# A fused four-block layer kernel: one split moved up, two row transfers with semaphores of their own, row numbers computed later

## The chip, the cores and the metric

The kernel runs on one core of one Trainium2 chip. The metric is the device time of one execution in microseconds (us), the median of the runs taken. One core has five engines that matter here: TensorE (PE, matmul; its weight loads are shown as PEld), VectorE (DVE), ScalarE (ACT), GpSimd (POOL) and SyncE (SP), which here issues most DMAs.

## The reference, cut to what matters

Four residual blocks follow each other on `x` of shape 8 x 128 x 512, all in float32. Block 0 is paged attention and an int8 product; it ends in

```python
weight_fp = weight_int8.astype(x.dtype) * scale[:, None]
out = jnp.einsum('bsd,od->bso', x, weight_fp) + bias
```

Block 1 is `hidden @ W.T + b + (hidden @ (2*mask-1)) * coeff`, with a 512 x 512 mask of its own for each of the 8 batch items, and then `x @ kernel + bias` with a LoRA pair picked by a one-hot `gate` and a shared LoRA pair. Block 2 is one of 8 adapters for each batch item, and then a mixture of 8 experts of which each row uses the best two:

```python
gate_logits = jnp.einsum('bsh,he->bse', x, gate_w)
top_vals, top_idx = jax.lax.top_k(gate_logits, TOP_K)
expert_out = jnp.einsum('bsh,eho->bseo', x, expert_w)
out = jnp.einsum('bseo,bse->bso', expert_out, w_e)
```

Block 3 is a gated feed-forward layer 512 -> 1376 -> 512 with LoRA parts on gate, up and down, whose rows are picked by `lora_indices` (rank 16), and then a base product with four small routed LoRA experts. After each block the result is added to `x`.

## The kernel before, in words

The program (`program`) has three layers with a barrier between them: `attention` (paged attention), `middle` (the int8 product and block 1) and `tail` (blocks 2 and 3). Every engine has its own instruction list, written out by hand, and every dependence is a semaphore wait. Products with float32 accuracy are made of three passes: each operand is split into a high part (a float32r copy by ScalarE, helper `hi`) and a low part (original minus high, by VectorE, helper `lo`), and `PARTS` lists high-high, high-low, low-high. So before nearly each product stand a ScalarE copy and a VectorE subtraction, and the order of these on the two engines sets when TensorE can go on. Helpers hide the place: all `hi` copies of `middle` have line L974, all its `lo` subtractions L1041, and in `tail` L1551 and L1732.

**middle.** 24 items: three phases (`ph` 0 the int8 product, 1 mask and sign product, 2 the product with LoRA) of eight batch items `b`. For item `i` TensorE transposes item `i + 2` (`turn`, L881), ScalarE and VectorE split it (`turned`), and TensorE multiplies (L944 in phase 0). It waits for `dve_t >= i + 1` and `dve_ev >= i - 1`, that is for the split and for the eviction of the item two before. In phase 0 VectorE multiplies the bank by the scale row (`rows[:, 0, :]`, L1072) and adds it to `xs` (L1075), to which GpSimd has added the bias row (`rows[:, 1, :]`, L845) in eight adds. SyncE issues two integer weight halves, then eight small transfers (four rows, coefficients, adapter numbers, the shared A and B matrices), all counted by one semaphore `small_land`, with the gate table between the first two, and then the large ones. VectorE builds `pick_raw` from the gate table (four multiplications, L1052), ScalarE copies it to `pick[:, 0]`, and VectorE subtracts for `pick[:, 1]`. `pick` is used by `effective_a` (L907, 48 products after item 5), which also needs the LoRA A matrix, transposed after item 3 (`turn_a`, L898) and split by both engines (`a_nat`). L805, L802 and L807 are SyncE's first issues.

**tail.** First eight adapter products (`adapted`, L1323): `weights(k)` splits adapter `k`'s weights on ScalarE and VectorE into `we[:, k % 2]`, two deep. Inside VectorE's list for `b == 3` stands `rows_of` (L1762 to L1774), thirteen instructions on tiles of 1 to 8 columns, nearly each waiting for the one before; they compute `idx`, the numbers of the LoRA rows. GpSimd waits for `idx_ready` and for `g_t` (the gate logits transposed out of the same tile) before it gathers all LoRA rows into `g` (L1297). Then come 8 experts x 8 batch items (`product`, L1372), one PSUM bank for each batch item; VectorE collects each bank with its routing weight (`gather`, L1810), and TensorE needs `e_acc` for a bank before it uses it for the next expert. `turn_a` of this stage (L1382) transposes `g`'s A rows after product (1, 0). In expert 7 the sums `xs` are transposed back and split (`to_x`), `lora_in` (L1411) computes the LoRA inputs for the two halves of the batch, and `lora_t` masks and splits them. The feed-forward part runs over 2 halves x 11 chunks: `gate_up` (L1457, L1464) needs the chunk's split weights (`gu_lo`), `silu` (L1667) frees its bank, `times`, `product_lo` and `down` (L1484, L1478) follow. `split_gu(m)` splits the gate and up weights of chunk `m`. `ahead_of(k)` names the chunk that is split while chunk `k` is worked on; `split_gu(1)` stands in `chunk(0)`, ahead of `times(0)`.

Of the kernel before, what the change touches and what calls it, by code (L numbers as in the profile page):

```python
# [13 lines left out]
P = 128  # L14
# [711 lines left out]
def middle(nc, ctx, sems, io, ident, xs, y, l_raw, ids_row, we, at):  # L726
# [39 lines left out]
    lane = sb("lane", [P, 1])  # L766

    small_land, gate_land, int_land = sem("small_land"), sem("gate_land"), pair("int_land")
    m_land, l_land, a_land, ad_hi, ad_lo = pair("m_land"), pair("l_land"), pair("a_land"), sem("m_ad_hi"), sem("m_ad_lo")
    pool_lane, pool_ids, pool_own, pool_gcol, pool_x0, pool_x1 = (  # L770
        sem(n) for n in ("pool_lane", "pool_ids", "pool_own", "pool_gcol", "pool_x0", "pool_x1"))
# [26 lines left out]

    @block.sync
    def _(sp):  # L800
        def row(dst, name):
            sp.dma_start(dst, io[name].rearrange("(a n) -> a n", a=1).to_broadcast([dst.shape[0], io[name].shape[0]])).then_inc(small_land, 16)  # L802
        for j in range(2):
            part = slice(j * DD // 2, (j + 1) * DD // 2)
            sp.dma_start(m_raw[:, 0, part], io["w_int"][:, part]).then_inc(int_land[j], 16)  # L805
        row(rows[:, 1, :], "bias0")
        sp.dma_start(gate[:, :, :], io["gate1"].rearrange("(a b) n -> a b n", a=1).to_broadcast([P, NB, LORAS1])).then_inc(gate_land, 16)  # L807
        row(rows[:, 0, :], "scale0")
        row(rows[:, 2, :], "bias1c")
        row(rows[:, 3, :], "bias1f")  # L810
        row(coeff[:, :], "coeff")
        row(ids[:, :], "ids2")
        sp.dma_start(was_raw[:, :, :].rearrange("p c r -> p (c r)"), io["w_as1"]).then_inc(small_land, 16)
        sp.dma_start(bs_raw[SLOTS * RANK1:P, :], io["w_bs1"]).then_inc(small_land, 16)
        sp.dma_start(l_raw[:, 0, :], io["w_a1"]).then_inc(l_land[0], 16)
        sp.dma_start(l_raw[:, 1, :], io["w_sc"]).then_inc(l_land[1], 16)
        sp.dma_start(m_raw[:, 1, :], io["mask"][0]).then_inc(m_land[1], 16)
        sp.wait_ge(pe_at, CH)
        sp.dma_start(l_raw[:, 0, :], io["w_b1"]).then_inc(l_land[0], 16)
        sp.wait_ge(act_w0, 2)  # L820
        sp.dma_start(m_raw[:, 0, :], io["mask"][1]).then_inc(m_land[0], 16)
        sp.wait_ge(act_wc, 1)
        sp.wait_ge(dve_wc, 1)
        sp.dma_start(l_raw[:, 1, :], io["w_ffn1"]).then_inc(l_land[1], 16)
        for b in range(2, NB):
            sp.wait_ge(act_sign, b - 1)
            sp.dma_start(m_raw[:, (b + 1) % 2, :], io["mask"][b]).then_inc(m_land[(b + 1) % 2], 16)

    @block.gpsimd
    def _(pool):  # L830
# [7 lines left out]
        for n in range(CH):  # L838
            part = slice(n * RANK1, (n + 1) * RANK1)
            pool.tensor_copy(gcol[part, :, :], gate[part, :, :].rearrange("p b (k n) -> p n k b", n=CH)[:, n, :, :]).then_inc(pool_gcol, 1)  # L840
        pool.wait_ge(small_land, 16 * 8)
        pool.wait_ge(pool_lane, 1)
        pool.wait_ge(pool_gcol, CH)
        for b in range(NB):
            pool.tensor_tensor(cols(xs, b), cols(xs, b), rows[:, 1, :], ALU.add).then_inc(pool_x0, 1)  # L845
        pool.tensor_copy(ids_f[:, :], ids[:, :]).then_inc(pool_ids, 1)
        pool.wait_ge(pool_ids, 1)
        pool.tensor_scalar(ids_f[:, :], ids_f[:, :], float(P), lane[:, 0:1], ALU.mult, ALU.add).then_inc(pool_ids, 1)
# [123 lines left out]
    def _(act):  # L972
# [19 lines left out]
        for i in range(ITEMS):  # L992
            b = i % NB
            if i + 2 < ITEMS + AHEAD3:
                turned(i + 2)
            if i == 0:
                act.wait_ge(dve_raw, CH)
                hi(pick[:, 0, :, :], pick_raw[:, :, :], act_pick)
            if i == 3:
# [4 lines left out]
                act.wait_ge(l_land[1], 16)  # L1004
                hi(wc[:, 0, :], l_raw[:, 1, :], act_wc)
            if i == 5:
                act.wait_ge(small_land, 16 * 8)
                hi(ae[:, 0, :, :, SLOTS * RANK1:P], was_raw[:, :, :].unsqueeze(2).to_broadcast([P, CH, SETS, RANK1]), act_ae)
                for c in range(CH):
                    act.wait_ge(pe_ae, c + 1)  # L1010
                    hi(ae[:, 0, c, 0:2, 0:SLOTS * RANK1], bank(TWO + c)[:, 0:2 * SLOTS * RANK1].rearrange("p (s n) -> p s n", s=2), act_ae)
                    hi(ae[:, 0, c, 2, 0:SLOTS * RANK1], bank(TWO + c)[:, set_cols(2)], act_ae)
# [26 lines left out]
    def _(dve):  # L1039
# [6 lines left out]

        dve.tensor_reduce(same[:, :], ident[:, :].rearrange("p (j r) -> p r j", j=CH), AX.X, ALU.add).then_inc(dve_same, 1)
        turned(0)
        dve.wait_ge(dve_same, 1)
        dve.wait_ge(pool_gcol, CH)  # L1050
        for k in range(CH):
            dve.tensor_tensor(pick_raw[:, k, :].rearrange("p (b r) -> p b r", b=NB),  # L1052
                              same[:, :].unsqueeze(1).to_broadcast([P, NB, RANK1]),
                              gcol[:, k, :].unsqueeze(2).to_broadcast([P, NB, RANK1]), ALU.mult).then_inc(dve_raw, 1)
        turned(1)
        dve.wait_ge(small_land, 16 * 8)
        dve.wait_ge(pool_own, 2 + SLOTS)
        for i in range(ITEMS):
            ph, b = i // NB, i % NB
            if i + 2 < ITEMS + AHEAD3:  # L1060
                turned(i + 2)
            if i == 0:
                dve.wait_ge(act_pick, 1)
                lo(pick[:, 1, :, :], pick_raw[:, :, :], pick[:, 0, :, :], dve_pick)
            if ph == 2:
# [5 lines left out]
            if ph == 0:  # L1071
# [2 lines left out]
                dve.wait_ge(dve_part, b + 1)  # L1074
                dve.tensor_tensor(result(i), result(i), t, ALU.add).then_inc(dve_ev, 1)  # L1075
            if ph == 1:
                dve.scalar_tensor_tensor(out=t, in0=bank(TWO + b % 2), scalar=coeff[:, b:b + 1], in1=rows[:, 2, :],
                                         op0=ALU.mult, op1=ALU.add).then_inc(dve_part, 1)
                dve.wait_ge(dve_part, NB + b + 1)
                dve.tensor_tensor(result(i), out, t, ALU.add).then_inc(dve_ev, 1)  # L1080
# [53 lines left out]
def tail(nc, ctx, sems, io, ident, xs, y, raw, ids_row, we, at):  # L1134
# [111 lines left out]

    def ahead_of(k):

        m = k + 1 if k < CHUNKS else k if k > CHUNKS else None
        return m if m is not None and m < 2 * FC else None  # L1250

    @block.sync
# [57 lines left out]
    def _(pe):  # L1310
# [110 lines left out]
        for e in range(EXPERTS):  # L1421
            for b in range(NB):
# [6 lines left out]
                    gates(1)  # L1429
                if e == 0 and b == 2:  # L1430
                    turn_gates(1)
                if e == 1 and b == 0:
                    turn_a()
                if e == 2 and b == 0:
                    turn_d()
# [113 lines left out]
    def _(act):  # L1549
# [102 lines left out]
            to_x(b)  # L1652
        lora_t(0)
        lora_t(1)
        to_x(NB - 2)
        to_x(NB - 1)
        lora_t(2)
# [60 lines left out]
    def _(dve):  # L1718
# [57 lines left out]
        for b in range(NB):  # L1776
            if b + 2 < NB:
                turned(b + 2)
            if b == 3:
                rows_of()  # L1780
                dve.wait_ge(wg_ready, 1)
                lo(wg[:, 1, :], wg_raw[:, :], wg[:, 0, :], wg_ready)
            if b + 2 <= NB:
                weights(b + 2)
            if b >= 1:
                turned_h(b - 1)
# [61 lines left out]
        for e in range(EXPERTS):  # L1848
            for b in range(NB):
                gather(e, b)  # L1850
                if e == 0 and b == 2:
                    dve.wait_ge(last_hi, 3)
                    lo(l_gu[:, 1, :], l_raw, l_gu[:, 0, :], last_lo)
                    lo(l_d[:, 1, :], ld_raw, l_d[:, 0, :], last_lo)
                if e == 0 and b == 4:
                    lo(wb[:, 1, :], wb_raw, wb[:, 0, :], last_lo)
                if e == 1 and b == 2:
                    for i in range(2):
                        dve.wait_ge(a_hi, i + 1)
                        lo(at3[:, i, 1, :], bank(6 + i), at3[:, i, 0, :], a_lo)  # L1860
                if 1 <= e < EXPERTS - 1 and b == 3:
                    weights(NB + e + 1)
                if e == 2 and b == 1:
                    dve.wait_ge(d_cp, 4)
                    lo(l_a[:, 1, :], bank(7)[0:FL, (FC - 8) * P:(FC - 7) * P], l_a[:, 0, :], d_cp)
# [29 lines left out]
        to_x(5)  # L1895
        lora_t(0)
        lora_t(1)
        to_x(6)
        to_x(7)
        lora_t(2)  # L1900
# [170 lines left out]
```

## Time and profile before

| what | us |
|---|---|
| median of 3 runs (1797.7 to 1801.93) | 1798.0 |
| the profiled execution | 1800.21 |
| its span, first to last instruction | 1798.4 |
| TensorE busy | 1730.3 (96%) |
| VectorE busy | 1235.1 (69%) |
| ScalarE busy | 890.5 (50%) |
| GpSimd busy | 845.5 (47%) |
| TensorE's idle time, by its waits: on `tl_w_b` at L1457 | 7.3 |
| at L1323 | 4.5 |
| on `at` (L1041) at L881 | 4.2 |
| at L944, without a named releaser | 2.8 |

The middle stage runs from about 1146.8 to 1280 us of the span, the tail from 1281.5 to its end. The mean granted clock of TensorE is 0.987 of full. In a timeline a row is: start in us, duration in us, engine, line, operation, output <- input, shape, number of instructions merged, and in brackets the idle time of the engine before it with what ended it. "issue" means that the profile shows no releaser.

### The profile page before, as it was taken

The page shows a single profiled execution, that of the slowest core. Times are in us where ns is not written, and L with a number is a line of the kernel's source. Part 1 is how long each engine was busy: PE and PEld are TensorE (multiplying, and loading weights), DVE is VectorE, ACT ScalarE, POOL GpSimd, SP SyncE. Part 2 cuts the span into 40 slices and gives each one's busy share as a digit, 9 for nine tenths or more (in the row PEclk, how much of TensorE's full clock was granted, in tenths as well). Part 3 has the DMA queues.
Part 4 walks back from the last instruction along what each step waited for, and adds up shares of the span by engine and source line. Part 5 has one row for each costly group of instructions (what it writes and reads, how often), then busy time and mean ns, then how long its engine had stood idle before and what let it go on. Part 6 is the DMA issues. An engine that isn't in the chain of part 4 may idle for free. (4 is left out here: it accounts for less than half of the span.)

```text
span 1798.4 us, 26398 instructions
## 1 busy us (share of the span) xinstructions
PE 1730.3 (96%) x9529; PEld 1483.8 (83%) x9529; DVE 1235.1 (69%) x2478; ACT 890.5 (50%) x2211; POOL 845.5 (47%) x830
## 2 busy tenths in 40 slices
PE   3999999999999999999999999699899998999999
PEld 3888888888888888888888888488778886887786
DVE  8788888888888888888888887475563434333332
ACT  5566666666666666666666565253431102332231
POOL 5777777776777777777777774130110002000000
PEclk9999999999999999999999999899999999999999
DMA  7333333333333333333332222352351100220120
GB/s 261 113 106 101 96 101 110 95 100 96 107 101 96 102 109 94 101 99 104 101 96 93 89 80 74 122 189 93 118 204 47 48 36 18 71 88 35 53 76 24
DMA packets 58642, 172.86 MB, mean 96 GB/s; under 512 B 14176, under 2 KB 14816, under 8 KB 54544
## 3 DMA queue, kind: packets, MB, share of 16 engines
q1 hardware_dynamic: 40752, 126.15, 20.3%
q0 software_dynamic: 17760, 45.02, 8.6%
q8 instruction: 77, 1.26, 0.3%
q14 instruction: 53, 0.43, 0.1%
HBM read 164.80 MB, written 6.31 MB: 95 GB/s over the span
## 5 line engine op out<-in xcount | busy, mean ns | idle before, releaser
L464 ACT ACTIVATE att_pt<-att_ps 128x512 fp32r<-128x512 f32 x320 | 191.8, 600 | 301.4 <-PE att_ps L346 301.3
L330 PE MATMUL att_ps<-att_w,att_x_pk 128*128 128x512 f32 (+1 forms) x1536 | 303.8, 348 | 26.3 <-DVE att_w L566 17.6
L566 DVE TENSOR_TENSOR att_pt<-att_ps,att_pt 128x512 fp32r<-128x512 f32 x320 | 220.8, 690 | 133.1 <-ACT att_pt L464 132.8
L295 POOL DMA_INDIRECT att_v_raw<-in_v_cache,att_idx_all x256 | 267.1, 1044 | 77.9 <-issue 77.9
L339 PE MATMUL att_ps<-att_kt,att_qt 128*128 128x320 f32 x1536 | 287.6, 322 | 3.5 <-DVE att_qt L566 3.0
L295 POOL DMA_INDIRECT att_k_raw<-in_k_cache,att_idx_all x256 | 250.6, 979 | 71.8 <-issue 68.8
L330 PEld LDWEIGHTS att_ps<-att_w,att_x_pk 128*128 128x128 f32 x1536 | 238.9, 192 | 54.7 <-issue 20.2
L352 PE MATMUL att_ps<-att_pt,att_v 128*128 128x512 f32 x960 | 279.7, 399 | 2.4 <-DVE att_pt L566 2.4
L339 PEld LDWEIGHTS att_ps<-att_kt,att_qt 128*128 128x128 f32 x1536 | 227.1, 189 | 3.9 <-DVE att_qt L566 3.2
L506 ACT ACTIVATE att_prob<-att_prob,att_low 128x640 f32<-128x640 f32 x256 | 210.9, 824 | 21.3 <-DVE att_low L660 21.3
L660 DVE CUSTOM_DVE_ANT_0 att_prob<-att_ps,att_mask 128x640 f32<-128x640 f32 x256 | 208.3, 814 | 0.7 <-PE att_ps L339 0.7
L346 PE MATMUL att_ps<-ident,att_prob 128*128 128x128 f32 x1280 | 192.2, 273 | 4.1 <-DVE att_qt L566 2.7
L346 PEld LDWEIGHTS att_ps<-ident,att_prob 128*128 128x128 f32 x1280 | 159.3, 140 | 39.5 <-DVE att_prob L702 4.7
L368 PE MATMUL att_ps<-att_w,att_ot 128*128 128x512 f32 x768 | 189.8, 396 | 1.8 <-DVE att_ot L566 1.8
L352 PEld LDWEIGHTS att_ps<-att_pt,att_v 128*128 128x128 f32 x960 | 167.4, 188 | 22.2 <-DVE att_pt L566 3.3
L1372 PE MATMUL tl_ps<-we,tl_ct 128*128 128x512 f32 x768 | 177.0, 390 | 0.0
L1372 PEld LDWEIGHTS tl_ps<-we,tl_ct 128*128 128x128 f32 x768 | 143.5, 188 | 29.8
L368 PEld LDWEIGHTS att_ps<-att_w,att_ot 128*128 128x128 f32 x768 | 139.6, 188 | 29.6 <-issue 2.4
L702 DVE TENSOR_SCALAR att_prob<-att_prob,att_inv 128x640 f32<-128x640 f32 x256 | 135.1, 590 | 2.2
L1457 PE MATMUL tl_ps<-tl_ct,we 128*128 128x512 f32 x480 | 117.8, 395 | 7.3 <-DVE tl_w_b L1732 7.3
L1457 PEld LDWEIGHTS tl_ps<-tl_ct,we 128*128 128x128 f32 x480 | 91.4, 191 | 27.3 <-DVE tl_w_b L1732 8.1
L309 POOL TENSOR_TENSOR att_rc<-att_ra,att_rb 128x640 f32<-128x640 f32 x64 | 100.5, 1570 | 27.0 <-DVE att_rb L636 27.0
(294 smaller groups left out, 2497.7 us busy)
## 6 DMA issues: line engine op xcount, KB each, us to landing
att_x_pk<-x_scr SPq DMA_DIRECT2D x62, 512.0 KB, 3.8
att_mask<-mask_scr SPq DMA_DIRECT2D x64, 320.0 KB, 3.6
att_w_raw<-in_w_all SPq DMA_DIRECT2D x56, 320.0 KB, 2.9
raw<-in_w SPq DMA_DIRECT2D x20, 768.0 KB, 4.3
mid_m_raw<-in_mask SPq DMA_DIRECT2D x8, 1024.0 KB, 5.1
raw<-in_w_exp SPq DMA_DIRECT2D x8, 1024.0 KB, 4.9
att_k_raw<-in_k_cache,att_idx_all POOLq DMA_INDIRECT x256, 2.6
att_v_raw<-in_v_cache,att_idx_all POOLq DMA_INDIRECT x256, 2.8
```

The lines of the kernel that those rows point to most:

```text
L295: pool.indirect_dma_start(out=raw[:, t % 2, k, :], out_offset=None, in_=rows, in_offset=bass.IndirectOffsetOnAxis(ap=idx_all[:, t, k:k + 1 ...
L330: mm = pe.matmul(ps[:, out:out + n], x_pk[:, t % 2, a, k, :], weights(t, b, col + k * n, n), start=(i == 0 and k == 0), stop=(i == 2 and k ...
L339: mm = pe.matmul(ps[:, base + half * 512:base + half * 512 + HALF_KEYS], qt[:, a, h * P:(h + 1) * P], kt[:, b, keys], start=(i == 0), stop ...
L346: mm = pe.transpose(ps[:, out + h * P:out + (h + 1) * P], prob[:, t % 2, h, k * P:(k + 1) * P], ident[:, :])
L352: mm = pe.matmul(ps[:, PS_O:PS_O + REP * P], v[:, t % 2, a, k, :], pt[:, k % 2, b, :], start=(k == 0 and i == 0), stop=(k == KB - 1 and i ...
L368: mm = pe.matmul(wo_bank(c), ot[:, a, h * P:(h + 1) * P], weights(c - 2, b, WO0 + h * D_MODEL, D_MODEL), start=(i == 0 and h == 0), stop=( ...
L464: act.activation(out, src, ACT.Copy).then_inc(done, 1)
L506: act.activation(prob[:, c % 2, h, :], prob[:, c % 2, h, :], ACT.Exp, bias=low[:, c % 2, h:h + 1], scale=-1.0, accum_out=total[:, c % 2, h ...
L566: dve.tensor_tensor(out, src, high.bitcast(F32), ALU.subtract).then_inc(done, 1)
L660: dve.tensor_tensor_reduce(out=prob[:, c % 2, h, :].rearrange("p (a k) -> p a k", a=2), in0=score_banks(h), in1=mask[:, c % 2, :].rearrang ...
L1372: mm = pe.matmul(bank(b), ct[:, b, a, c, :], we[:, e % 2, w_, c * D_MODEL:(c + 1) * D_MODEL], start=(q == 0 and c == 0), stop=(q == 2 and ...
L1457: pe.matmul(out, w, ct[:, h * HT:(h + 1) * HT, b, c, :], start=(q == 0 and c == 0), stop=False)
```

## The change

In `middle` the scale and the bias row are issued first, in this order, and get semaphores of their own (`scale_land`, `bias_land`); the other six small transfers keep `small_land`. VectorE waits for the scale row alone before its items and for the six others first in phase 1; GpSimd waits for the bias row alone before its adds and for the six others after them. The four multiplications for `pick_raw` move on VectorE from before `turned(1)` into item 1, the ScalarE copy of `pick` from item 0 to item 2, the VectorE subtraction from item 0 to item 3. In `tail` `rows_of` moves from the adapter loop (`b == 3`) to behind the second collection of expert 0; `turn_a` moves from behind product (1, 0) to behind product (1, 3), and its split on VectorE one collection later; the split of the next expert's weights moves one collection earlier (`b == 2`). `split_gu(1)` moves on both engines from `chunk(0)` to behind `lora_t(1)`.

```diff
@@ middle, SyncE
-        def row(dst, name):
+        def row(dst, name, done=small_land):
...
-        row(rows[:, 1, :], "bias0")
+        row(rows[:, 0, :], "scale0", scale_land)
+        row(rows[:, 1, :], "bias0", bias_land)
         sp.dma_start(gate[:, :, :], ...).then_inc(gate_land, 16)
-        row(rows[:, 0, :], "scale0")
@@ middle, GpSimd
-        pool.wait_ge(small_land, 16 * 8)
+        pool.wait_ge(bias_land, 16)
...
             pool.tensor_tensor(cols(xs, b), cols(xs, b), rows[:, 1, :], ALU.add).then_inc(pool_x0, 1)
+        pool.wait_ge(small_land, 16 * 6)
@@ middle, ScalarE
-            if i == 0:
+            if i == 2:
                 act.wait_ge(dve_raw, CH)
                 hi(pick[:, 0, :, :], pick_raw[:, :, :], act_pick)
...
-                act.wait_ge(small_land, 16 * 8)
+                act.wait_ge(small_land, 16 * 6)
@@ middle, VectorE
         turned(0)
-        dve.wait_ge(dve_same, 1)
-        dve.wait_ge(pool_gcol, CH)
-        for k in range(CH):
-            dve.tensor_tensor(pick_raw[:, k, :]...
         turned(1)
-        dve.wait_ge(small_land, 16 * 8)
+        dve.wait_ge(scale_land, 16)
...
-            if i == 0:
+            if i == 1:
+                dve.wait_ge(dve_same, 1)
+                dve.wait_ge(pool_gcol, CH)
+                for k in range(CH):
+                    dve.tensor_tensor(pick_raw[:, k, :]...
+            if i == 3:
                 dve.wait_ge(act_pick, 1)
                 lo(pick[:, 1, :, :], pick_raw[:, :, :], pick[:, 0, :, :], dve_pick)
...
             if ph == 1:
+                dve.wait_ge(small_land, 16 * 6)
@@ tail
-        m = k + 1 if k < CHUNKS else k if k > CHUNKS else None
+        m = k + 1 if 0 < k < CHUNKS else k if k > CHUNKS else None
@@ tail, TensorE
-                if e == 1 and b == 0:
+                if e == 1 and b == 3:
                     turn_a()
@@ tail, ScalarE and VectorE
         lora_t(0)
         lora_t(1)
+        split_gu(1)
@@ tail, VectorE
             if b == 3:
-                rows_of()
...
                 gather(e, b)
+                if e == 0 and b == 1:
+                    rows_of()
...
-                if e == 1 and b == 2:
+                if 1 <= e < EXPERTS - 1 and b == 2:
+                    weights(NB + e + 1)
+                if e == 1 and b == 3:
                     for i in range(2):
                         dve.wait_ge(a_hi, i + 1)
                         lo(at3[:, i, 1, :], bank(6 + i), at3[:, i, 0, :], a_lo)
-                if 1 <= e < EXPERTS - 1 and b == 3:
-                    weights(NB + e + 1)
```

## Rows read from the trace of the kernel before

**Rows 1.** The page's first part: busy time, share and instructions of each engine.

```profile
PE 1730.3 (96%) x9529; PEld 1483.8 (83%) x9529; DVE 1235.1 (69%) x2478; ACT 890.5 (50%) x2211; POOL 845.5 (47%) x830
```

**Rows 2.** The timeline of the middle stage's first items, up to the second phase.

```profile
1151.95 3.75 PE L944 MATMUL mid_ps<-mid_wk,at 128*128 128x512 f32 x8 [1.97 <-ACT mid_wk L974]
1154.12 1.43 DVE L1052 TENSOR_TENSOR mid_pick_raw<-mid_same,mid_gcol 128x256 f32<-128x256 f32 x4 [5.31 <-POOL mid_gcol L840]
1156.97 2.43 PE L944 MATMUL mid_ps<-mid_wk,at 128*128 128x512 f32 x8
1161.66 0.69 DVE L1041 TENSOR_TENSOR at<-mid_ps,at 128x512 fp32r<-128x512 f32 x1 [5.51 <-DMA mid_bs_raw<-in_w_bs]
1161.71 12.27 POOL L845 TENSOR_TENSOR xs<-xs,mid_rows 128x512 f32<-128x512 f32 x8 [7.70 <-DMA mid_bs_raw<-in_w_bs]
1162.27 1.80 DVE L1041 TENSOR_TENSOR mid_wk<-mid_pick_raw,mid_wk 128x1024 fp32r<-128x1024 f32 x1
1165.84 3.75 PE L944 MATMUL mid_ps<-mid_wk,at 128*128 128x512 f32 x8 [2.77 <-issue]
1172.59 1.91 PE L898 MATMUL mid_ps<-ident,raw 128*128 128x128 f32 x16
...
1178.90 5.92 PE L907 MATMUL mid_ps<-mid_wk,we 128*128 128x256 f32 x48
1185.01 2.10 PE L944 MATMUL mid_ps<-mid_wk,at 128*128 128x512 f32 x8
1187.30 2.10 PE L944 MATMUL mid_ps<-mid_wk,at 128*128 128x512 f32 x8
```

**Rows 3.** Groups of VectorE's instructions, 1162 to 1174: busy us, mean ns.

```profile
L1075 DVE TENSOR_TENSOR xs<-xs,mid_tmp 128x512 f32<-128x512 f32 x4 | 4.7, 1174 | 0.4
```

**Rows 4.** The same groups, 1176 to 1184.

```profile
L1075 DVE TENSOR_TENSOR xs<-xs,mid_tmp 128x512 f32<-128x512 f32 x2 | 1.4, 692 | 0.2
```

**Rows 5.** DMA issues of the middle's start: KB each, us from issue to landing.

```profile
raw<-in_w_a SPq DMA_DIRECT2D x1, 1024.0 KB, 10.8
mid_rows<-in_scale SPq DMA_DIRECT2D x1, 256.0 KB, 5.4
```

**Rows 6.** One window: us, busy (x) by engine, PEclk, DMA share, GB/s.

```profile
1521.80:1528.70 6.90, 0.00 (x0) 0.00 (x0) 3.88 (x7) 4.48 (x7) 0.00 (x0) 0.83 0.34 114
```

**Rows 7.** The timeline at the fifth and sixth adapter product.

```profile
1298.71 0.16 DVE L1762 CAST tl_ids_f<-tl_ids 128x8 f32<-128x8 int32 x1
1301.23 1.91 ACT L1551 ACTIVATE we<-raw 128x2048 fp32r<-128x2048 f32 x1
1301.30 2.28 DVE L1732 TENSOR_TENSOR we<-raw,we 128x2048 fp32r<-128x2048 f32 x1
1303.68 4.58 PE L1323 MATMUL tl_ps<-we,at 128*128 128x512 f32 x12 [2.10 <-issue]
```

**Rows 8.** The timeline in expert 0.

```profile
1331.47 16.63 PE L1372 MATMUL tl_ps<-we,tl_ct 128*128 128x512 f32 x72
...
1332.32 0.94 POOL L1297 DMA_INDIRECT tl_g<-in_lora,tl_idx  x1 [33.52 <-issue]
...
1338.01 2.07 DVE L1810 SCALAR_TENSOR_TENSOR xs<-tl_ps,tl_weight,xs 128x512 f32<-128x512 f32 x3
```

**Rows 9.** The landing of GpSimd's gather of the LoRA rows.

```profile
tl_g<-in_lora,tl_idx POOLq DMA_INDIRECT x1, 11.7
```

**Rows 10.** The timeline from the second LoRA product to chunk 1.

```profile
1510.94 1.28 DVE L1732 TENSOR_TENSOR tl_ct<-tl_ps,tl_ct 128x512 fp32r<-128x512 f32 x2
...
1516.20 5.60 PE L1411 MATMUL tl_ps<-tl_ct,at 128*128 128x512 f32 x24
...
1525.22 0.60 ACT L1667 ACTIVATE y<-tl_ps 128x512 f32<-128x512 f32 x1
...
1527.10 1.23 DVE L1732 TENSOR_TENSOR we<-raw,we 128x1024 fp32r<-128x1024 f32 x1 [2.19 <-ACT tl_w_b L1551]
...
1528.72 5.07 PE L1457 MATMUL tl_ps<-tl_ct,we 128*128 128x512 f32 x12 [6.92 <-DVE tl_w_b L1732]
```

More of the change, by code:

```diff
@@ L768, in middle @@
     small_land, gate_land, int_land = sem("small_land"), sem("gate_land"), pair("int_land")
+    scale_land, bias_land = sem("scale_land"), sem("bias_land")
     m_land, l_land, a_land, ad_hi, ad_lo = pair("m_land"), pair("l_land"), pair("a_land"), sem("m_ad_hi"), sem("m_ad_lo")
@@ L800, in _ @@
     def _(sp):
-        def row(dst, name):
-            sp.dma_start(dst, io[name].rearrange("(a n) -> a n", a=1).to_broadcast([dst.shape[0], io[name].shape[0]])).then_inc(small_land, 16)
+        def row(dst, name, done=small_land):
+            sp.dma_start(dst, io[name].rearrange("(a n) -> a n", a=1).to_broadcast([dst.shape[0], io[name].shape[0]])).then_inc(done, 16)
         for j in range(2):
@@ L1048, in _ @@
         turned(0)
-        dve.wait_ge(dve_same, 1)
-        dve.wait_ge(pool_gcol, CH)
-        for k in range(CH):
-            dve.tensor_tensor(pick_raw[:, k, :].rearrange("p (b r) -> p b r", b=NB),
-                              same[:, :].unsqueeze(1).to_broadcast([P, NB, RANK1]),
-                              gcol[:, k, :].unsqueeze(2).to_broadcast([P, NB, RANK1]), ALU.mult).then_inc(dve_raw, 1)
         turned(1)
-        dve.wait_ge(small_land, 16 * 8)
+        dve.wait_ge(scale_land, 16)
         dve.wait_ge(pool_own, 2 + SLOTS)
@@ L1061, in _ @@
                 turned(i + 2)
-            if i == 0:
+            if i == 1:
+                dve.wait_ge(dve_same, 1)
+                dve.wait_ge(pool_gcol, CH)
+                for k in range(CH):
+                    dve.tensor_tensor(pick_raw[:, k, :].rearrange("p (b r) -> p b r", b=NB),
+                                      same[:, :].unsqueeze(1).to_broadcast([P, NB, RANK1]),
+                                      gcol[:, k, :].unsqueeze(2).to_broadcast([P, NB, RANK1]), ALU.mult).then_inc(dve_raw, 1)
+            if i == 3:
                 dve.wait_ge(act_pick, 1)
@@ L1897, in _ @@
         lora_t(1)
+        split_gu(1)
         to_x(6)
```

## The prediction, made before the changed kernel was run

> **What bounds the kernel now.** I first read the page's first part: TensorE is busy for 1730.3 us of a span of 1798.4 us, and VectorE for only 1235.1 [rows 1]. So the sum is not about engine work, which the change leaves as it is, but about the few places where TensorE stands still and where it then runs slowly. The waits and the timeline show three such places that the diff touches: the first items of the middle stage, the sixth adapter product of the last stage, and the turn from chunk 0 to chunk 1. Elsewhere in these two stages TensorE's matmuls follow each other, so whatever TensorE gains at one of the three should reach the end.
>
> **Part 1, separate semaphores in the middle.** Before, VectorE and GpSimd both stand at the wait for eight landings until 1161.66 and 1161.71 us [rows 2]; the last of the eight is the shared B matrix. Their first work needs only the scale row and the bias row. The scale row, third in SyncE's queue behind the integer weights, landed 5.4 us after its issue [rows 5]. In the new order the two rows are issued first and second, some 0.9 and 0.5 us ahead of where the scale row was, so they are there by about 1153.5. The gate table then is a place later; its four copies on GpSimd, before at 1153, end near 1154.5.
>
> I walk the items through. TensorE's product 0 ends at 1151.95 + 3.75 = 1155.70 as before, since it waits for the integer weights. Product 1 runs at 1156.97 for 2.43 us before [rows 2] and hardly moves. From then on nothing but data should hold TensorE: transpose and product follow at a pitch of 1187.30 - 1185.01 = 2.29 us [rows 2]. With product 1 ending at 1159.2, two items to 1163.8, the LoRA A transposes (1.91 us, of which 1.75 before the next) to 1165.5 and two items to 1170.1, the effective-A products would start at 1170.1; before they start at 1178.90 [rows 2]. A matrix lands 10.8 us after its issue at 1153.12, at 1163.9 [rows 5], just when it is wanted. TensorE's own floor thus gives 8.8 us. Part of this is the clock: product 2 took 3.75 us after standing, against 2.10 at full clock [rows 2].
>
> VectorE is the rival for that start. Item 0 from 1155.85: multiply 0.68 (it reads 512 columns of PSUM as the split does, which takes 0.69 [rows 2]), add 1.17, to 1157.7. Item 1: split 0.68, the four moved pick multiplications 1.43, multiply, add, to 1161.7. Item 2: 2.5 us, to 1164.2. Item 3: the pick split 1.80 more, and an add no longer disturbed (0.69), to 1168.0; then the four splits of A, each 0.69 less a little overlap, 2.5, to 1170.5 [rows 2 to 4]. The add counts 1.17 and not 0.69 because that is what four of them took while GpSimd was adding the bias [rows 3], against 0.69 with GpSimd idle [rows 4]; GpSimd's eight adds of 12.27 us now run from 1154.5 to 1167 and lie beside the same VectorE work. The four pick multiplications have not run beside them in this trace: at least they lose nothing, at most each waits for one GpSimd add, 12.27/8 = 1.53 us, so 6.1 together. The nearest row is the add's extra 0.48; with half its elements I take 0.33 each, 1.3 in all. VectorE is then ready at 1171.9, and **the first term is 1178.9 - 1171.9 = 7.0 us**; its ends are 8.8 (TensorE's floor) and 2.3 (VectorE ready at 1176.6, with four full waits). The rest of the eight landings are waited for by GpSimd after its adds and by VectorE in the second phase, when they have long been there. The ScalarE pick copy moves behind item 2's split, where ScalarE has nothing else to do. SyncE's later loads hang on semaphores that come 7 us earlier too, so none becomes late.
>
> **Part 2, LoRA row numbers.** Thirteen tiny VectorE instructions start at 1298.71 and the split of the next adapter's weights starts behind them at 1301.30; without them it would start at 1298.9, when ScalarE's copy is done. TensorE waits 2.10 us for that split and then takes 4.58 us for a product [rows 7] that at full clock takes 16.63 / 6 = 2.77 from start to start [rows 8] and some 0.2 more to its modelled end, so 3.0. Both would go: 2.1 + 1.6 = 3.7 us at this product. What is late next is ScalarE's copy of the following adapter's weights, which does not move (1301.23 + 1.91 = 1303.1, and the split takes 2.3 us after it): the next product can start at about 1305.5, where TensorE alone would be ready at 1304.9, and the one after at 1309.5. The shift settles at 3.6 and, after the same step for expert 0's weights, at 2.9. **Second term: 2.9 us** (ends 1.3, if the clock drops here all the same, and 3.7).
>
> The thirteen instructions come back after two of expert 0's collections. These start at 1338.01 [rows 8]; TensorE is then several products ahead of needing their banks, as it meets them again only one expert later, so 2.4 us there cost nothing. But the row numbers are what GpSimd's gather of the LoRA rows waits for. Before it went out at 1332.32, held by the gate transposes [rows 8]; now it goes at 1338.0 - 2.9 + 1.4 + 2.4 + 0.8 = 1339.7 and lands, at 11.7 us [rows 9], at 1351.4. The transposes of A that need it are moved from after product (1,0), which ends at 1331.47 + 16.63 = 1348.1 [rows 8], to after product (1,3): 1348.1 - 2.9 + 3 x 2.77 = 1353.5. That leaves 2.1 us, and the transfer should be shorter, since the expert load that shared its time is now ahead of it. Cost taken: nothing. Moving the weights split one collection earlier is free: VectorE waits for TensorE before nearly each collection.
>
> **Part 3, the second chunk's split.** Silu(0) starts at 1525.22 and TensorE could use its bank at 1525.85. It starts at 1528.72 because VectorE does the splits of chunk 1 (1.23 us, then the small one of 0.42) only from 1527.10, after ScalarE's copies [rows 10]. Done earlier, TensorE starts at 1525.9: 2.8 us. The idle time of 6.92 us shrinks to 4.1. The granted clock over this idle stretch is 0.83 of full [rows 6], so it stood at its upper level, 2.4 GHz, for two thirds of 6.9 us and fell to 1.2 GHz at about 1526.35; the product then took 5.07 us against 3.0 [rows 10]. TensorE, idle since 1521.8, would resume just before that fall, and I assume it comes all the same, as it came in the adapter product that had begun after 2.1 us of idling; that one lost 1.6 us [rows 7], this one 2.1. **Third term: 2.8 + 0.5 = 3.3 us**, ends 2.8 (the same loss) and 4.9 (no fall). Its cost in the new place: ScalarE 1.5 us and VectorE 1.7 us between the second LoRA product and the last two x splits. Those end at 1512.2 before; some 2.1 us later is 1514.4, and TensorE wants them at 1516.20 [rows 10]. Cover enough; beyond 1.8 us it would cost one for one.
>
> **Sum.** 7.0 + 2.9 + 3.3 = 13.2 us. The profiled execution took 1800.21 us (span 1798.4 and 1.8 around it), so 1787.0 for its like. The median of the three runs is 1798.0, 2.2 us lower, which gives **1784.8 us**.
>
> **Rivals.**
> - *Full blocking.* VectorE's pick multiplications each wait for a whole GpSimd add. Against it: the adds lost 0.48 us on average, not 1.5 [rows 3, 4]. The middle gives 2.3, the sum is 8.5, the time 1789.5. The Trainium skill has a rule of this kind, in "SBUF — State Buffer", section "Who interferes with whom": a VectorE instruction with two SBUF inputs contends with a GpSimd one that reads SBUF, and the loser blocks fully instead of sharing. By that rule the moved multiplications are a worse neighbour than the PSUM reads around them; the trace agrees that such pairs disturb each other (1.17 against 0.69 us), though not with a whole instruction lost each time.
> - *The clock is kind.* No fall at chunk 1, and the middle reaches TensorE's floor: 8.8 + 2.9 + 4.9 = 16.6, the time 1781.4. For it: a stretch of 4.1 us idle is shorter than the 4.6 after which the level fell in this place. Against it: the adapter product fell after a shorter one.
> - *The rows do not come early.* The semaphores are separate, yet scale and bias are seen only when the batch of transfers is through, near 1161. Against it: the gate table, second of them, was used at 1153 by its own semaphore. Then the middle gives only the pick split moved away, about 1 us: sum 7.2, time 1790.8.
> - *Slower than before.* The gather of the LoRA rows lands after TensorE has come to product (1,3). It costs one for one from 13.8 us of landing time, and turns the whole change to a loss only beyond 13.8 + 13.2 = 27 us, against 11.7 seen. Two microseconds of it are thinkable, 13 hardly.
>
> **How the numbers follow.** The forecast (1783 to 1787, with all three stalls gone or shrunk as worked out) 0.64; full blocking 0.10; kind clock 0.11; the rows not early 0.06; the clock falling at a new place, 1.6 to 3 us back, so 1787 to 1789, 0.06; the gather late 0.03, of which 0.01 slower than before. To leave out no more than 0.2 the range runs from 1781 to 1790. About 0.3% (5.4 us) is what a measurement of this kernel can tell from no change: faster 0.94, same 0.04, slower 0.02.
>
> **What would show it.** In the changed kernel's timeline: VectorE's first multiply by the scale row within half a microsecond of product 0's end; GpSimd's adds from about 1154.5; the effective-A products near 1172; no gap above 0.7 us between adapter products; the LoRA gather out near 1332 (all later times there stand 7 us lower than in this text) and landed before the moved transposes; TensorE resuming with silu(0)'s end after about 4 us, at half clock soon after. Wrong would be: TensorE waiting on VectorE in items 2 to 5 for more than 2 us in all, or a new wait for the gather or for the last x split.

## The result, and the profile after

The changed kernel takes **1793.46 us** (median of 11 runs) beside 1798.45 us of the kernel before on the same chip (11 runs): 5.0 us less, ratio 0.9971 with a 95% interval of 0.9962 to 0.9980. The forecast was 1784.8 us with a range of 1781 to 1790, a gain of 13.2. So the direction was right, and the forecast gain was more than twice the measured one.

| | before | after |
|---|---|---|
| median | 1798.45 | 1793.46 |
| profiled execution | 1800.21 | 1792.07 |
| its span | 1798.4 | 1790.3 |
| middle stage, first transpose to first transpose of the last stage | 134.75 | 132.28 |
| from there to product (0,0) | 34.71 | 33.39 |
| from the first LoRA product to gate_up(1) | 25.78 | 23.03 |
| from gate_up(1) to the second half's down product | 150.08 | 149.59 |

The two profiled executions are 8.1 us apart, 3.1 more than the medians: that of before lay 1.8 us above its median, that of after 1.4 below. A term read from these two must therefore be checked on more executions, and the experiments do that.

The page's first part shows the same numbers of instructions and busy times that differ by less than 3 us [rows 1], so the shorter span is a matter of waits and clock:

```profile
PE 1729.5 (97%) x9529; PEld 1484.3 (83%) x9529; DVE 1237.8 (69%) x2478; ACT 890.6 (50%) x2211; POOL 843.8 (47%) x830
```

**The middle stage.** The timeline of its first items (start, duration, engine, line, operation, count, idle before and releaser), to be laid beside [rows 2]:

```profile
1152.52 3.75 PE L946 MATMUL mid_ps<-mid_wk,at 128*128 128x512 f32 x8 [2.03 <-ACT mid_wk L976]
...
1155.40 11.58 POOL L846 TENSOR_TENSOR xs<-xs,mid_rows 128x512 f32<-128x512 f32 x8 [0.18 <-POOL mid_gcol L841]
1156.30 0.69 DVE L1075 TENSOR_TENSOR mid_tmp<-mid_ps,mid_rows 128x512 f32<-128x512 f32 x1 [1.36 <-PE mid_ps L946]
1157.11 1.35 DVE L1078 TENSOR_TENSOR xs<-xs,mid_tmp 128x512 f32<-128x512 f32 x1
...
1158.98 5.17 DVE L1062 TENSOR_TENSOR mid_pick_raw<-mid_same,mid_gcol 128x256 f32<-128x256 f32 x4
...
1164.86 0.97 DVE L1078 TENSOR_TENSOR xs<-xs,mid_tmp 128x512 f32<-128x512 f32 x1
...
1165.93 3.75 PE L946 MATMUL mid_ps<-mid_wk,at 128*128 128x512 f32 x8 [3.74 <-issue]
...
1169.48 3.01 PE L900 MATMUL mid_ps<-ident,raw 128*128 128x128 f32 x16
...
1172.06 1.96 DVE L1043 TENSOR_TENSOR we<-mid_ps,we 128x512 fp32r<-128x512 f32 x3 [0.16 <-ACT we L976]
...
1176.91 1.36 PE L909 MATMUL mid_ps<-mid_wk,we 128*128 128x256 f32 x10
```

The stall of 5.5 us on the eight landings is gone: the rows come early, GpSimd adds from 1155.40, VectorE multiplies 0.03 us after product 0. But the four pick multiplications, 1.43 us before, now take 5.17. The view of line 1062 alone gives their shortest, middle and longest time in ns, and that of line 846 GpSimd's adds; the last line is the multiplications' in the kernel before:

```profile
L1062 DVE TENSOR_TENSOR mid_pick_raw<-mid_same,mid_gcol x4: 916/1489/1504, 1159.0 to 1162.7; 128x256 f32<-128x256 f32 x4
...
L846 POOL TENSOR_TENSOR xs<-xs,mid_rows x8: 1276/1457/1749, 1155.4 to 1165.2; 128x512 f32<-128x512 f32 x8
...
L1052 DVE TENSOR_TENSOR mid_pick_raw<-mid_same,mid_gcol x4: 419/420/425, 1154.1 to 1155.1; 128x256 f32<-128x256 f32 x4
```

A multiplication now lasts as long as one GpSimd add, not its own 0.42 us. TensorE stands for 3.74 us and goes on at 1165.93, 0.1 us after the add of item 1, which stands behind the multiplications, has ended (1164.86 + 0.97). Product 3 then takes 3.75 us at a granted clock of 0.50 of full, and the transposes of A 3.01 us at 0.63, against 2.10 and 1.91 us at full clock. One standstill went and another of nearly its size came.

**The adapter products.** The timeline of TensorE at the stage's start and around the sixth product [rows 7]:

```profile
1279.61 0.63 PE L1318 MATMUL tl_ps<-ident,xs 128*128 128x128 f32 x4 [2.10 <-PEq L70]
1280.00 4.59 PE L1327 MATMUL tl_ps<-we,at 128*128 128x512 f32 x12
...
1300.96 3.00 PE L1327 MATMUL tl_ps<-we,at 128*128 128x512 f32 x12
...
1305.21 2.97 PE L1327 MATMUL tl_ps<-we,at 128*128 128x512 f32 x12 [0.81 <-issue]
...
1313.00 3.02 PE L1376 MATMUL tl_ps<-we,tl_ct 128*128 128x512 f32 x12 [0.76 <-DVE we L1737]
```

The sixth product (1300.96) starts without a wait and takes 3.00 us. The waits that are left are 0.81 and 0.76, as worked out for the copies and splits that do not move. New is the 4.59 us of the first product, which nothing in the change touches.

**Expert 0.** The row numbers and GpSimd's gather, and its landing (KB each, us from issue to landing), beside [rows 8, 9]:

```profile
1335.91 0.16 DVE L1767 CAST tl_ids_f<-tl_ids 128x8 f32<-128x8 int32 x1
...
1338.67 0.94 POOL L1301 DMA_INDIRECT tl_g<-in_lora,tl_idx  x1 [40.24 <-DVE tl_idx L1778]
...
1352.82 1.03 PE L1386 MATMUL tl_ps<-ident,tl_g 128*128 128x128 f32 x8
```

```profile
tl_g<-in_lora,tl_idx POOLq DMA_INDIRECT x1, 10.3
```

The thirteen instructions take 2.6 us and make nobody wait. The gather landed at 1338.67 + 10.3 = 1349.0 us, 3.8 us before the transposes that need it.

**Chunk 1.** The timeline from the moved split to the first product of chunk 1 [rows 10]:

```profile
1508.05 1.92 DVE L1737 TENSOR_TENSOR we<-raw,we 128x1024 fp32r<-128x1024 f32 x1 [0.32 <-ACT tl_w_b L1555]
...
1512.91 5.60 PE L1415 MATMUL tl_ps<-tl_ct,at 128*128 128x512 f32 x24
...
1520.64 1.28 ACT L1672 ACT_TABLE_LOAD   x1
1521.94 0.60 ACT L1672 ACTIVATE y<-tl_ps 128x512 f32<-128x512 f32 x1
...
1522.68 4.58 PE L1461 MATMUL tl_ps<-tl_ct,we 128*128 128x512 f32 x12 [4.17 <-ACT y L1672]
```

TensorE now resumes with silu(0)'s end: 4.17 us of idling instead of 6.92, and 4.58 us for the product instead of 5.07. The moved split (1.92 us, since it too stands beside GpSimd's adds) delays nobody; the LoRA product at 1512.91 has no wait. Of the 4.17 us that are left, 1.28 are ScalarE's load of an activation table, straight ahead of silu(0); whether TensorE would resume sooner with that load elsewhere was not tested.

### The profile page after: what moved, and what is told of

The parts are those of the page before. It is cut to its first block and busy times, and to the rows that moved or that the text cites. A ratio compares the mean times of both kernels' runs of the same rounds, so it can differ in the third digit from the quotient of the medians.

```text
span 1790.3 us, 26406 instructions
## 1 busy us (share of the span) xinstructions
PE 1729.5 (97%) x9529; PEld 1484.3 (83%) x9529; DVE 1237.8 (69%) x2478; ACT 890.6 (50%) x2211; POOL 843.8 (47%) x830
## 5 line engine op out<-in xcount | busy, mean ns | idle before, releaser
L330 PE MATMUL att_ps<-att_w,att_x_pk 128*128 128x512 f32 (+1 forms) x1536 | 302.5, 347 | 24.8 <-DVE att_w L566 17.8
L1461 PEld LDWEIGHTS tl_ps<-tl_ct,we 128*128 128x128 f32 x480 | 91.0, 190 | 24.4 <-issue 4.6
```

The lines of the kernel that those rows point to most:

```text
L330: mm = pe.matmul(ps[:, out:out + n], x_pk[:, t % 2, a, k, :], weights(t, b, col + k * n, n), start=(i == 0 and k == 0), stop=(i == 2 and k ...
L1461: pe.matmul(out, w, ct[:, h * HT:(h + 1) * HT, b, c, :], start=(q == 0 and c == 0), stop=False)
```

## The experiments

Each median below stands beside that of the kernel before, run on the same chip.

**The three parts alone, and the whole again.** Each of the first three holds one part of the diff on top of the kernel before; `a_again` is the changed kernel.

```diff
p1_middle   + scale_land, bias_land; pick_raw at item 1, pick copy at item 2, pick split at item 3
p2_rows     + rows_of() after gather(0, 1); turn_a() after product(1, 3); weights one collection earlier
p3_split    + split_gu(1) behind lora_t(1)
```

> Only the middle stage's part of the change (separate semaphores, row order, pick multiplications in item 1, pick copy in item 2, pick split in item 3); the last stage is that of before. Theory A, from the trace of after: the four pick multiplications stand beside GpSimd's adds and each waits for one whole add, so they take 5.2 us together instead of 1.43 and TensorE loses some 3.9 us plus a product at half clock. The effective-A products then start only 2.5 us earlier against the stage's start, and the kernel gains 2.5 us: 1795.9 beside 1798.4. Theory B, my prediction's 7.0 us: 1791.4, with the multiplications at 2.7 us together. Either way the last stage should show the stalls of before (2.1 us at the sixth adapter product, 6.9 us at the turn of the chunks).

> Only the LoRA row numbers' part (row numbers behind expert 0's second collection, transposes of A behind product (1,3), weight splits one collection earlier). Theory A, from the two traces: 2.9 us less between the stage's start and the LoRA products, clock falls at unchanged places aside: 1795.5 beside 1798.4. Theory B: the clock fall which the stall at the sixth adapter product caused before only moves to another product of the stage, so that 1.6 us of it come back: 1797.1. The first adapter product tells: 3.0 us as before, or 4.6 as in the whole change.

> Only the second chunk's split moved up. Theory A: the idle time before gate_up(1) falls from 6.9 to 4.2 us and the product behind it still loses its clock: 3.25 us less, 1795.1 beside 1798.4. Theory B: with the split gone from its old place, later steps of the last stage shift so that another fall of the clock (product after the fourth expert's routing in the second half, 4.5 us before against 2.9 after) goes too: 4.9 us less, 1793.5.

> The whole change once more, beside its three parts on one chip. Theory A: the parts add up (2.5 + 2.9 + 3.3 = 8.7 us), and the median lies at 1789.7 beside 1798.4. Theory B: the median stays where it was measured, 5.0 us below before, since the places at which the clock falls are not the same with all three parts together; then the three parts gain more one by one than together. In the profile theory B asks for a product at half clock at a place where before has none, the first adapter product above all (4.6 us instead of 3.0).

| | median | before | ratio, 95% interval |
|---|---|---|---|
| middle alone | 1798.03 | 1799.16 | 0.9991 (0.9982 to 1.0000) |
| row numbers alone | 1796.71 | 1799.16 | 0.9984 (0.9975 to 0.9993) |
| split alone | 1796.41 | 1799.16 | 0.9983 (0.9974 to 0.9992) |
| all three | 1793.15 | 1799.16 | 0.9967 (0.9955 to 0.9979) |

By medians the parts give 1.1, 2.5 and 2.8 us, 6.3 together, and the whole 6.0: they add up, as far as intervals of about 1.6 us to either side of each part can tell. The middle alone is the small one, and its interval just reaches no change. Of the expectations for the whole, theory A was right that the parts add up, but to 6 us and not to 8.7; the sign that theory B asked for, a first adapter product of 4.6 us, is there too (4.59), but it also came in the run of the split alone (4.58), so that it is no effect of all three parts together. In the run of the middle alone the multiplications are slow as in the whole, as theory A said, though the gain is less than the 2.5 us it named:

```profile
L1062 DVE TENSOR_TENSOR mid_pick_raw<-mid_same,mid_gcol x4: 907/1479/1506, 1160.3 to 1164.0; 128x256 f32<-128x256 f32 x4
```

Why less than the 2.5 us read from the two profiles? The runs with the old middle tell. In the second part's run the stall on the landings is shorter than in the profiled run of before (3.88 us at VectorE, 5.51 there [rows 2]):

```profile
1162.14 0.69 DVE L1041 TENSOR_TENSOR at<-mid_ps,at 128x512 fp32r<-128x512 f32 x1 [3.88 <-DMA mid_bs_raw<-in_w_bs]
```

The last of the eight landed 9.0 us after its issue in the profile that I had, 6.9 and 8.0 in the other two with that code. The middle took 134.75 us in the first and 132.43 and 132.74 in the others, a mean of 133.3; with the new code it took 132.28, 132.67, 130.77 and 132.44 (whole, whole again, part alone, and the run with the extra products below), a mean of 132.0. That is 1.3 us, from few profiles that differ by 2 us among themselves, and in line with the 1.1 of the medians. The stretch from product 0 to the effective-A products says the same: 26.95 us in the profile of before, 24.8 and 25.1 in the other two with the old code. **The profile of before had shown a rather long wait.**

For the second part theory A holds: from the stage's start to product (0,0) its run took 31.83 us against 34.71, 2.88 less, with the first product at full clock. For the third, the stretch to gate_up(1) went from 25.78 to 23.02. Theory B of that run named a clock fall that vanishes further on, at the down product at the second half's start. In the profile it did vanish (2.88 us against 4.49), but the two profiles of the changed kernel have that product at 2.89 and at 4.50, so the profile gives no ground to put it down to the moved split, and the median gained 2.8 us and not 4.9. The product behind the idle time took 5.46 us here, more than the 4.58 of the whole.

**GpSimd made to pause.** On top of the whole change:

```diff
         for b in range(NB):
+            if b == 2:
+                pool.wait_ge(dve_raw, CH)
             pool.tensor_tensor(cols(xs, b), cols(xs, b), rows[:, 1, :], ALU.add)
```

> The whole change, and GpSimd waits after its second bias add until VectorE's four pick multiplications are done. Theory A (each multiplication with two SBUF inputs waits for a whole GpSimd add): without neighbours the four take 1.43 us as in the kernel before, TensorE's product 3 starts 3.7 us earlier and at full clock, the effective-A products start at about 1171.5 instead of 1176.9, and the kernel gains 4 to 5.5 us more: 1788 to 1789.5 beside 1793.3 of the change. Theory B (the moved multiplications were slow for another reason, their place behind item 1's split): they stay at 5 us, and GpSimd's pause delays the middle on top: 1793 to 1796. Theory C: they get fast but the middle is then held by the arrival of the matrix A or by the clock, so that the kernel gains less than 2 us.

1787.85 us (before 1799.61, ratio 0.9942, 0.9928 to 0.9956). The view of the multiplications' line:

```profile
L1064 DVE TENSOR_TENSOR mid_pick_raw<-mid_same,mid_gcol x4: 407/410/411, 1159.4 to 1160.4; 128x256 f32<-128x256 f32 x4
```

Theory A. Same place, same operands, no neighbour: 410 ns instead of 1489. The effective-A products start 19.6 us after product 0 (24.4 in the change, 24.8 to 26.95 before), and the kernel is 11.8 us below before, where the change is 5.0 to 6.0.

**One input from PSUM.** GpSimd runs as in the change; only the block of ones moves:

```diff
-    same = sb("same", [P, RANK1])
+    same = bank(AUX)[:, 0:RANK1]
```

> The whole change, and the block of ones that the pick multiplications read lies in a free PSUM bank instead of in SBUF, so that each has one SBUF input; GpSimd's adds run beside them as in the change. Theory A (it takes two SBUF inputs on VectorE to be held up by GpSimd): the four take about 1.5 us, as with the pause, and the kernel gains 4 to 5.5 us over the change: 1788 to 1789.5. Theory B (any VectorE instruction with an SBUF input and many short pieces suffers beside GpSimd): they stay between 3 and 5 us, and the time is 1791 to 1793.

1789.85 us (before 1799.61, ratio 0.9956, 0.9943 to 0.9970).

The multiplications' line, and GpSimd's adds in the timeline:

```profile
L1062 DVE TENSOR_TENSOR mid_pick_raw<-mid_ps,mid_gcol x4: 406/406/406, 1160.4 to 1161.4; 128x256 f32<-128x256 f32 x4
```

```profile
1156.81 11.35 POOL L846 TENSOR_TENSOR xs<-xs,mid_rows 128x512 f32<-128x512 f32 x8 [0.18 <-POOL mid_gcol L841]
```

GpSimd's eight adds span 1156.8 to 1168.2 and lie over all four multiplications, which take 406 ns all the same. So these multiplications are held up only with both inputs in SBUF, and theory B falls. The median lies 9.8 us below before, 0.35 us above the upper end of theory A's range; the first adapter product was slow in this profile (4.58 us) and not in that of the pause (3.02).

**Work for TensorE where it stands.** On top of the whole change, ahead of gate_up(1):

```diff
+            if k == 1:
+                for q in range(14):
+                    pe.matmul(bank(PZ), ct[:, 0, 0, 0, :], ct[:, 0:HT, 0, 0, :], start=True, stop=True)
```

> The whole change, and 14 extra products (128 by 512, into a free PSUM bank that nobody reads) ahead of gate_up(1), where TensorE stands 4.2 us; they are work beside the computation and leave its results alone. Theory A (the product behind loses its clock because TensorE stood still): the 14 fill 3.0 us of the 4.2, gate_up(1) starts when it did and its first product takes 3.0 us instead of 4.6; gain 1.6 us, 1791.7 beside 1793.3. Theory B (the clock falls there whatever TensorE did, or falls at the next place instead): the first product or one soon after still takes 4.6 us, and the time is that of the change.

1791.23 us (before 1799.61, ratio 0.9956, 0.9943 to 0.9970). The timeline of TensorE there:

```profile
1517.46 3.33 PE L1451 MATMUL tl_ps<-tl_ct 128*128 128x512 f32 x14
1521.79 3.01 PE L1464 MATMUL tl_ps<-tl_ct,we 128*128 128x512 f32 x12 [1.00 <-ACT y L1675]
```

Theory A: the idle time shrinks to 1.00 us, the product starts at silu's end as before and takes 3.01 us instead of 4.58. The stretch from gate_up(1) to the second half's down product took 148.0 us instead of 149.6. The median is 8.4 us below before, 2.4 to 3.4 more than the change; the trace accounts for 1.6 of it, and as the change was measured on other chips the intervals of the two overlap. The next experiment settles it on one chip.

**Both together.** The block of ones in PSUM and the 14 products.

> The block of ones in PSUM and the 14 extra products together, on top of the whole change: the candidate that could beat both kernels. If both theories A hold, 5.5 to 7 us below the change: 1786.3 to 1787.8. If a clock fall that is avoided comes back elsewhere, the sum is smaller than that of the two alone.

1786.13 us (before 1799.61, ratio 0.9930, 0.9916 to 0.9944), 13.5 us below before. It beats both kernels, and the two gains add up (9.8 and 8.4, less the 5.0 to 6.0 of the change that both contain). This run and the two before it are from one chip, and their times do not overlap: 1785.47 to 1786.9 us with both, 1788.77 to 1793.34 with the block in PSUM alone, 1789.6 to 1792.52 with the products alone. By the medians the products are worth 3.7 us there and the block in PSUM 5.1.

**The scaled product left in PSUM.** Alone on top of the change, and on top of the candidate:

```diff
             if ph == 0:
+                t = out
                 dve.tensor_tensor(t, out, rows[:, 0, :], ALU.mult)
```

> The whole change, and in the middle's first phase the product scaled by the scale row stays in its PSUM bank instead of going to an SBUF tile, so that VectorE's eight adds of it read one SBUF input each. The pick multiplications keep their two SBUF inputs. Theory A (two SBUF inputs are what GpSimd's adds hold up): the adds take 0.69 us each instead of 1.35 and 0.97 for the first two, while the pick multiplications stay at 5 us; TensorE waits for those, so the kernel gains 0.3 to 1 us: 1792.5 beside 1793.3. Theory B (the adds were slow because of their writes to the same rows as GpSimd's): they stay slow.

> The candidate with the block of ones in PSUM and the 14 extra products, and the scaled product left in PSUM as well, so that no VectorE instruction of items 0 to 4 but the pick split and those of the row numbers reads two SBUF inputs beside GpSimd's adds. Theory A: the first six adds fall from 1.1 to 0.69 us each, VectorE reaches the splits of A 2 us earlier, and up to 2 us are gained over the 1786.1 of the candidate: 1784.5. Theory B: TensorE's own pitch and the landing of A then hold the effective-A products, and the gain is below 0.7 us.

Alone: 1793.20 us (before 1798.67, ratio 0.9974, 0.9963 to 0.9984), no better than the change by its median. The multiplications stay slow there (5.39 us for the four) and the adds take 0.69 us, so theory A of that run holds for both, and theory B, that the writes made the adds slow, falls. With the candidate: 1786.63 us (before 1798.67, ratio 0.9944, 0.9930 to 0.9958). The adds beside GpSimd fall to 0.69 us in this run too, by the view of their line, and GpSimd's own adds with them:

```profile
L1079 DVE TENSOR_TENSOR xs<-xs,mid_ps x8: 686/688/691, 1156.5 to 1181.2; 128x512 f32<-128x512 f32 x8
...
L846 POOL TENSOR_TENSOR xs<-xs,mid_rows x8: 1273/1287/2264, 1155.0 to 1163.8; 128x512 f32<-128x512 f32 x8
```

The timeline of TensorE in that run:

```profile
1159.19 2.10 PE L946 MATMUL mid_ps<-mid_wk,at 128*128 128x512 f32 x8
1161.13 0.60 PE L883 MATMUL mid_ps<-ident,y 128*128 128x128 f32 x4
1161.49 2.09 PE L946 MATMUL mid_ps<-mid_wk,at 128*128 128x512 f32 x8
1163.41 1.91 PE L900 MATMUL mid_ps<-ident,raw 128*128 128x128 f32 x16
...
1169.72 1.48 PE L909 MATMUL mid_ps<-mid_wk,we 128*128 128x256 f32 x11
```

In this profile TensorE's work has no gap, and the effective-A products start 17.8 us after product 0 (19.3 in the candidate). That 1.5 us did not show in the medians: 12.0 us below before here, 13.5 for the candidate on another chip, the intervals overlapping. Whether the last edit gains anything stays open.

## Why the prediction was wrong, point by point

**Part 1 failed, by one term: what the four pick multiplications lose beside GpSimd's adds.** The sentence is: "The nearest row is the add's extra 0.48; with half its elements I take 0.33 each, 1.3 in all." The multiplications took 5.17 us, not 1.43 + 1.3 = 2.7: the term was 3.7 us. Behind that, TensorE stood 3.74 us and product 3 and the transposes ran slowly (1.65 and 1.1 us more), so the effective-A products started 24.4 us after product 0, where the prediction's 1171.9 asked for 20.0. The path was another too: the prediction let VectorE's splits of A come last, but they had ended at 1174.02 (1172.06 + 1.96), and it was TensorE that came late, from the standstill at product 3. The rest of the walk fits: with the cause taken away the pause run gave 19.6, and with the adds freed as well 17.8, where "TensorE's own floor" said 1170.1 - 1151.95 = 18.2.

What misled me was a mean. The adds of [rows 3] were 0.48 us longer on average, and I read that as a general slowing that shrinks with the elements. In truth each such instruction waits for the GpSimd add that is under way: in the trace of before, each of the four adds of [rows 3] ends 0.55 us after a GpSimd add has ended, however long it had waited (950 to 1617 ns in all), and in that of after, each of the four multiplications ends 0.28 us after one. The adds stood between PSUM reads, so they came upon a GpSimd add part way through; and four multiplications in a row each find the next one just begun. The wait goes both ways: a GpSimd add takes 1.28 us where it meets no such instruction, 1.44 to 1.47 beside a multiplication and 2.26 beside the pick split. The Trainium skill says this in "SBUF — State Buffer", section "Who interferes with whom": the ports that VectorE and GpSimd share are an exclusive lock, a VectorE instruction with two SBUF inputs contends with a GpSimd one that reads SBUF, and one with at most one SBUF input, outside the 2-port modes, does not. The prediction weighed it and gave it 0.10; the runs agree with it, with 1489 ns beside GpSimd's 1457, 410 without it, and 406 with one input in PSUM.

The rival *full blocking* had the mechanism and gave 2.3 us for the middle; the two profiles show 2.5. The nearness is luck in part: its 2.3 rests on VectorE being ready at 1176.6, and VectorE was ready 2.6 us before that, while TensorE was late. Its total of 1789.5 was still 4 us low: over more executions the middle gave 1.1 to 1.3. The other 1.2 us are the wait of [rows 2], long in that one execution (9.0 us of landing against 6.9 and 8.0), which I took as fixed. Another 0.5 us is the product's term in part 3 (below), and what is then left lies within the intervals of the parts.

**Part 2 was right in mechanism and size**: 2.88 us in the run of this part alone, forecast 2.9, with waits left of 0.81 and 0.76 us, a little over the 0.7 that its sign allowed. The gather was issued later and landed with 3.8 us to spare, where I had 2.1 and said that the transfer should be shorter (10.3 against 11.7).

**Part 3 was right in its idle time**: 2.75 us, forecast 2.8. That the clock would fall there all the same also came true, in all six profiles with 4.17 us of idling. The term of 0.5 for the product hit the 0.49 of the two profiles by luck: the product took from 4.41 to 5.46 us in those six, 4.84 on average, and 5.07, 4.78 and 4.49 us in the three with the old idle time, 4.78 on average. So no gain at the product is shown, and the part is worth its idle time.

**The clock elsewhere.** I gave 0.06 to "the clock falling at a new place, 1.6 to 3 us back". The first adapter product of the last stage, behind an unchanged standstill of 2.1 us, took 3.0 us in before and 4.6 in after. But it was slow (4.2 to 4.6 us) in 7 of the 12 profiles, that of the split alone with the old middle among them, and in 5 not; among those with the new middle it was slow in the whole change (twice), in the middle alone, in the PSUM run and in both with the scaled product in PSUM, and at full clock in the other three. So it is no effect of this change that I can show, rather a spread of up to 1.6 us that comes with the old middle and with the new. The down product at the second half's start does the same: 4.49 us in before, 2.89 in after, and 4.50 in the second profile of the changed kernel, where the stretch from there to TensorE's last group of products is 1.6 us longer again (112.34 against 110.72). So of the 8.1 us between the first two profiles 1.6 belong to that product and 1.2 to the long landing, and the first adapter product takes 1.6 off. What decides it was not tested.

**The other rivals.** The rows did come early, and neither the gather nor the last x splits made TensorE wait, so these two fall. *The clock is kind* fell in both of its halves.

**The sum again**, with what was measured in the terms' place: 1.1 to 1.3 (middle) + 2.9 + 2.75 is 6.8 to 7.0 us; the medians say 5.0 with 95% from 3.6 to 6.8 in the first comparison, and 6.0 (3.8 to 8.1) in the second. The sum lies in the second interval and at the upper end of the first; what may be missing, 1 to 2 us, was not found at one place.

## What to carry to other kernels

When work moves beside another engine's, ask of each moved instruction where its inputs lie: a mean taken from its neighbours hides whether one waits a part of the other's instruction or all of it, and a row of short ones can each pay the full length of a long one. Here, moving one small operand to PSUM took that price away, and no cost of it shows in the trace. And a wait for a transfer, or the clock behind a short standstill, should be read from several executions before it becomes a term of a few microseconds.

## What was not expected of the hardware

- A VectorE multiplication of 128x256 took 1489 ns beside GpSimd adds of 1457 ns with both inputs in SBUF, and 406 ns beside the same adds with one input in PSUM. I had expected a share lost, not the whole. The GpSimd adds pay as well: 1.44 to 1.47 us each beside such a multiplication, 1.28 without one.
- Fourteen products that nobody needs made the kernel faster, by 3.7 us on one chip on top of the block in PSUM: the product behind them took 3.01 us instead of 4.58, at a granted clock of 1.00 instead of 0.63, with TensorE standing 1.0 us ahead of it and not 4.2. The trace shows 1.6 of the 3.7.
- The same standstill of 2.1 us at the last stage's start cost the product behind it 1.2 to 1.6 us in 7 of 12 profiles and nothing in 5.
